# Conditioners without GpSimd, f16 routers, and a down product by tokens in a four-layer mixture kernel

### What is the reference?

```python
# conditioner of layers 0 and 3: 8 experts of 64 units, top 2, and a shared one of 128 units
logits = (x @ wt.T + repeat(g @ wg.T, s)) / 2
w = normalised top-2 of softmax(logits)
y_all = einsum('etm,emh->eth', leaky(x @ w_gate[e]) * (x @ w_up[e]), w_down)
y = sum over top 2 of w * y_all  +  leaky(x @ sw_gate) * (x @ sw_up) @ sw_down
# FFN of layer 3: 8 experts of 256 units, top 2
h = silu(x @ gate_w[e] + gate_b) * (x @ up_w[e] + up_b)
y = einsum('ne,ned->nd', probs, h @ down_w[e] + down_b)
```

### What does the change do?

Four things. (1) Conditioners: expert weighting moves from GpSimd to VectorE, the down product becomes one f32 product with `cond_down`, the lag falls from four steps to three, spreads are issued together after the up products, the weight halves are made by ScalarE and VectorE alone, and the part of the logits that comes from the condition is computed at the start of the kernel. (2) Routers of the conditioners and the dense FFNs run as three f16 products per tile, after the input's split. (3) Dummy products are put before and after the wait ahead of conditioner and dense FFNs (except at the first stage). (4) The last FFN's down product puts tokens on the partitions; VectorE adds it, weighted, into `sums` in one pass; biases come from a small product, and the sums are turned back at the end.

```diff
-COND_LAG = 4
+COND_LAG = 3
+            def keep_clock(n):
+                for _ in range(n):
+                    mm(psum[:, 6, :], ident16[:, 0:P], h_hi[:, 0, :], start=True, stop=True)
+            def condition_logits():
+                pe.wait_ge(cond_rep, 1)
+                for t in range(TILES):
+                    last = mm(psum[:, 3, 16 * t:16 * t + 16], nxt[0:64, t * P:(t + 1) * P],
+                              small[0:64, SMALL["cond0_wg"][0]:SMALL["cond0_wg"][0] + 16], start=True, stop=True)
+                last.then_inc(cond_mm, 1)
...
             def router(st):
+                pe.wait_ge(router_lo, 1)
+                pe.wait_ge(*s.at("split", 1))
                 for t in range(TILES):
-                    last = mm(o, src[:, t * P:(t + 1) * P], sm(f"{st}_router"), start=True, stop=not extra)
...
+                    mm(o, hi, router_half(0, st), start=True, stop=False)
+                    mm(o, hi, router_half(1, st), start=False, stop=False)
+                    last = mm(o, lo, router_half(0, st), start=False, stop=True)
...
# last FFN, TensorE
+                    if gated:
+                        for t in range(4):
+                            out = psum[:, 4 + half, t * P:(t + 1) * P]
+                            hi, lo = (h[:, j % RING, t * P:(t + 1) * P] for h in (h_hi, h_lo))
+                            mm(out, hi, w_hi[:, w0:w0 + P], start=c == 0 and t == 0, stop=False)
+                            mm(out, hi, w_lo[:, w0:w0 + P], start=False, stop=False)
+                            last = mm(out, lo, w_hi[:, w0:w0 + P], start=False,
+                                      stop=c == C - 1 and t == 3)
+                def bias_sums():
+                    for t in range(TILES):
+                        out = psum[:, 6 + t // 4, (t % 4) * P:(t % 4 + 1) * P]
+                        mm(out, wT_full[:, t * P:(t + 1) * P], b2_hi, start=True, stop=False)
+                        last = mm(out, wT_full[:, t * P:(t + 1) * P], b2_lo, start=False, stop=True)
+                def turn_sums():
+                    for t in range(TILES):
+                        last = pe.transpose(psum[:, 6 + t // 4, (t % 4) * P:(t % 4 + 1) * P], sums[:, t, :], ident)
...
# last FFN, VectorE: no accumulate, and weigh
+                    if gated:
+                        for t in range(4):
+                            a = sums[:, 4 * half + t, :]
+                            last = stt(a, psum[:, 4 + half, t * P:(t + 1) * P],
+                                       w_token[:, 4 * half + t, bass.ds(2 * i + slot, 1)], a, ALU.mult, ALU.add)
...
-                low_half(0, "up", 0)
                 split_input(st)
+                low_half(0, "up", 0)
...
# conditioner, TensorE
+                def down(j):
+                    pe.wait_ge(*s.at("prod" if j < 2 else "weighed", j + 1))
+                    mm(psum[:, 4 + half, :], cond_down[:, chunk, :], h32[:, j % RING, :], start=chunk == 0,
+                       stop=chunk == COND_CHUNKS - 1).then_inc(s["down"], 1)
+                for k in range(2, steps + COND_LAG):
+                    if k < steps:
+                        up(k)
+                    if k in COND_SPREAD:
+                        spread(st, first, end - first)
...
+                        down(k - COND_LAG)
# conditioner, VectorE
+                def product(k):
+                    chain.step(stt(gate, gate, 0.01, gate, ALU.mult, ALU.max))
+                    stt(h32[:, r, :], up, WSCALE ** -2, gate, ALU.mult, ALU.mult).then_inc(s["prod"], 1)
+                    if chunk:
+                        tt(h32[:, r, :], h32[:, r, :], wide[:, chunk - 1, half * HALF:(half + 1) * HALF], ALU.mult)
...
# stages, TensorE
+                if family(st) == "moe" and st != stages[0]:
+                    keep_clock(16 if st[:4] == "cond" else 4)
                 if family(st) != "norm":
                     ready(pe, st)
+                if family(st) == "moe" and st != stages[0]:
+                    keep_clock(5)
```

More of the change, by code:

```diff
@@ L216, in signals_of @@
         steps, n = ffn_steps(st), 1 if cond else EXPERTS // 2
-        wide = 8 if cond else 2 * EXPERTS
+        wide = 8 if cond else 4 if gated else 2 * EXPERTS
         second = 0 if cond else n
         outs = 0 if cond else 2 * EXPERTS
-        sums = max(outs - 1, 0)
-        return dict(logits=1, lg_sb=1, ex=1, w16=1, wT=1, wTsb=1, spread=wide, spread_sb=wide, split=1,
+        sums = 0 if gated else max(outs - 1, 0)
+        return dict(logits=1, lg_sb=1, ex=1, w16=1, wT=1, wTsb=1, spread=wide, spread_sb=2 if gated else wide, split=1,
+                    b2=16 if gated else 0, b2_hi=int(gated), b2_lo=int(gated),
                     w_dma0=16 * n, w_dma1=16 * second, w_hi0=2 * n, w_hi1=2 * second, w_split0=2 * n,
                     w_split1=2 * second,
-                    gate=steps if cond or gated else 0, up=steps, act=steps, hid=steps, down=steps, wtd=outs, acc=sums,
-                    rep=1 if cond else 0, weighed=steps - 2 if cond else 0,
-                    prod=steps if cond or gated else 0, high=steps if cond or gated else 0)
+                    gate=steps if cond or gated else 0, up=steps, act=steps, hid=0 if cond else steps, down=steps, wtd=outs, acc=sums,
+                    weighed=steps if cond else 0, down_w=int(cond),
+                    prod=steps if cond or gated else 0, high=steps if gated else 0)
     if family(st) == "route":
@@ L246 @@
 HOME_OF = {**{("route", n): "moe" for n in ("logits", "lg_sb", "ex", "up", "act", "hid", "down")},
-           **{("self", n): "att" for n in ("sc", "ex", "rsum", "p", "pt", "pt_sb", "pv")}}
+           **{("self", n): "att" for n in ("sc", "ex", "rsum", "p", "pt", "pt_sb", "pv", "zeroed", "k_sb", "wo")}}
 class Signals:
@@ L331, in build_program @@
         rel = tok
+        b2_rows32 = tok[:, 0, :]
+        b2_hi = tok[:, 1, 0:64].bitcast(F16)
+        b2_lo = tok[:, 1, 64:128].bitcast(F16)
+        w_token = tok[:, 2, 0:64].rearrange("p (t e) -> p t e", e=EXPERTS)
+        sums = nxt[:, :].rearrange("p (t d) -> p t d", d=P)
         relT = oT[0:16, 0:TOK]
@@ L342, in rw, with router_half @@
             return rows[0:p, at:at + width]
+        cond_stage = w_stage[:, 0:COND_COLS].rearrange("p (c k n) -> p c k n", k=3, n=P)
+        cond_hi = w_hi[:, 0:COND_COLS].rearrange("p (c k n) -> p c k n", k=3, n=P)
+        cond_lo = w_lo[:, 0:COND_COLS].rearrange("p (c k n) -> p c k n", k=3, n=P)
+        cond_down = bm[:, 0:COND_CHUNKS * P].rearrange("p (c n) -> p c n", n=P)
+        cond_logits = sm("relw1").rearrange("p (l n) -> p l n", l=2)
+        def router_half(k, st):
+            at = SMALL[f"{st}_router"][0] - SMALL["cond0_router"][0]
+            return router16[:, k, at:at + EXPERTS]
         ident = sm("ident")
@@ L370, in build_program @@
         out_done = sem("out_done")
+        router_hi, router_lo, cond_rep, cond_mm = (sem(n) for n in ("router_hi", "router_lo", "cond_rep", "cond_mm"))
         S, shared, count = {}, {}, {}
@@ L632, in self_attention @@
                     pool.tensor_tensor(o, e, w, ALU.mult).then_inc(s["p"], 1)
[L634 to L648, removed]
             def route(st):
@@ L783, in down @@
                     w0 = slot * 1024 + (n_up * C + c) * P
+                    if gated:
[6 more added lines that the diff above has]
+                                      stop=c == C - 1 and t == 3)
+                        last.then_inc(s["down"], 1)
+                        return
                     mm3(psum[:, 4 + half, :], (w_hi[:, w0:w0 + P], w_lo[:, w0:w0 + P]),
                         (h_hi[:, j % RING, :], h_lo[:, j % RING, :]), c == 0, c == C - 1).then_inc(s["down"], 1)
+                def bias_sums():
+                    pe.wait_ge(*s.at("wTsb", 1))
+                    pe.wait_ge(*s.at("b2_lo", 1))
+                    for t in range(TILES):
+                        out = psum[:, 6 + t // 4, (t % 4) * P:(t % 4 + 1) * P]
+                        mm(out, wT_full[:, t * P:(t + 1) * P], b2_hi, start=True, stop=False)
+                        last = mm(out, wT_full[:, t * P:(t + 1) * P], b2_lo, start=False, stop=True)
+                        if t % 4 == 3:
+                            last.then_inc(s["spread"], 1)
+                def turn_sums():
+                    for t in range(TILES):
+                        if t % 4 == 0:
+                            pe.wait_ge(*s.at("wtd", 2 * EXPERTS - 1 + t // 4))
+                        last = pe.transpose(psum[:, 6 + t // 4, (t % 4) * P:(t % 4 + 1) * P], sums[:, t, :], ident)
+                        if t % 4 == 3:
+                            last.then_inc(s["spread"], 1)
                 router(st)
@@ L790, in ffn @@
                     first = at["pieces"] * (k - at["spread"])
-                    pieces = iter(range(max(first, 0), min(max(first + at["pieces"], 0), 2 * EXPERTS)))
+                    pieces = iter(range(max(first, 0), min(max(first + at["pieces"], 0), 0 if gated else 2 * EXPERTS)))
```

(166 more changed lines are left out.)

47 lines of the change are left out of this document (19 added, 28 removed).

### Where does the old version spend its time?

One profiled execution on the slowest core, in us unless ns is written; L12 is line 12 of the kernel. 1 busy time (PEld: TensorE's weight loads), 2 busy tenths in 40 slices (PEclk: granted clock), 3 DMA queues, 4 the chain that ended last, 5 costly groups with the idle time before them and its releaser, 6 DMA issues. The chain is left out here.

```text
span 710.5 us, 10244 instructions
## 1 busy us (share of the span) xinstructions
PE 601.3 (85%) x2996; PEld 325.9 (46%) x2996; DVE 518.3 (73%) x1136; ACT 461.3 (65%) x860; POOL 156.6 (22%) x156
## 2 busy tenths in 40 slices
PE   4966794899988999979899877778999978688995
PEld 3424573567443444434574456643444453233332
DVE  3797654846066799984983268576899978777998
ACT  5645463358748999847468455348999835358763
POOL 2250767635100000055153302100000023300000
PEclk9995797899987999999899999989999969779999
DMA  8602121000020010100000000000010110000110
GB/s 332 225 1 89 46 47 53 1 0 1 1 94 30 31 60 30 60 0 1 0 1 1 0 1 0 1 30 31 31 60 30 56 46 0 0 23 23 50 40 30
DMA packets 10492, 27.67 MB, mean 39 GB/s; under 512 B 1888, under 2 KB 4192, under 8 KB 10192
## 3 DMA queue, kind: packets, MB, share of 16 engines
q1 hardware_dynamic: 9344, 24.02, 9.9%
q0 software_dynamic: 960, 1.97, 1.1%
q10 hardware_dynamic: 144, 1.15, 0.4%
HBM read 25.04 MB, written 2.10 MB: 38 GB/s over the span
## 5 line engine op out<-in xcount | busy, mean ns | idle before, releaser
L700 PE MATMUL psum<-in_hi,w_hi 128*128 128x512 f16 x264 | 105.5, 399 | 13.0 <-DVE h L1403 6.1
L701 PE MATMUL psum<-in_lo,w_hi 128*128 128x512 f16 x264 | 105.1, 398 | 0.0
L702 PE MATMUL psum<-in_hi,w_lo 128*128 128x512 f16 x264 | 104.5, 396 | 0.0
L1287 DVE TENSOR_TENSOR h_lo<-h,h_hi 128x512 f16<-128x512 f32 x128 | 86.9, 688 | 12.3 <-ACT h L1856 10.6
L1856 ACT ACTIVATE h<-psum,w_bias 128x512 f32<-128x512 f32 x128 | 87.1, 685 | 2.0 <-PE psum L702 1.6
L700 PE MATMUL psum<-h_hi,w_hi 128*128 128x512 f16 x180 | 70.4, 391 | 9.3 <-DVE h_lo L1410 7.7
L701 PE MATMUL psum<-h_lo,w_hi 128*128 128x512 f16 x180 | 70.3, 390 | 0.0
L702 PE MATMUL psum<-h_hi,w_lo 128*128 128x512 f16 x180 | 70.1, 389 | 0.0
L1854 ACT ACTIVATE h_hi<-psum,w_bias 128x512 f16<-128x512 f32 x80 | 55.2, 689 | 13.5 <-PE psum L702 11.7
L700 PEld LDWEIGHTS psum<-in_hi,w_hi 128*128 128x128 f16 x264 | 26.7, 101 | 51.4 <-issue 14.9
L1976 ACT ACTIVATE oT<-psum,small 64x512 f32<-64x512 f32 x64 | 43.5, 680 | 3.0 <-PE psum L957 1.7
(11 more groups left out here) (266 smaller groups left out, 1341.1 us busy)
## 6 DMA issues: line engine op xcount, KB each, us to landing
w_stage<-in_ffn_w SPq DMA_DIRECT2D x16, 514.5 KB, 3.4
w_stage<-in_ffn_w SPq DMA_DIRECT2D x8, 386.5 KB, 3.0
q<-in_ffn_w SPq DMA_DIRECT2D x6, 512.0 KB, 13.0
w_stage<-in_cond_w SPq DMA_DIRECT2D x2, 960.0 KB, 6.5
att_w<-in_att_w SPq DMA_DIRECT2D x1, 1120.0 KB, 11.2
att_w<-in_att_w ACTq DMA_DIRECT2D x1, 1120.0 KB, 5.2
vbd<-in_ffn_w SPq DMA_DIRECT2D x2, 512.0 KB, 15.7
small<-in_small SPq DMA_DIRECT2D x1, 578.0 KB, 3.5
```

Source lines behind the costliest of these rows:

```text
L700: mm(out, w[0], x[0], start=start, stop=False)
L701: mm(out, w[0], x[1], start=False, stop=False)
L702: return mm(out, w[1], x[0], start=False, stop=stop)
L1287: tt(h_lo[:, r, :], h32[:, r, :], h_hi[:, r, :], ALU.subtract).then_inc(s["hid"], 1)
```

### What were the times without the change?

| | |
|---|---|
| median of 3 runs (708.81 to 711.40) | 710.84 us |
| profiled execution: own time, span | 712.36 us, 710.5 us |
| busy PE, DVE, ACT, POOL | 601.3, 518.3, 461.3, 156.6 us |
| mean granted clock | 0.917 |
| late conditioner, residual ready to last output | 574.2 to 620.1 us |
| last FFN, from there to the end of VectorE's work | 620.1 to 708.1 us |
| weighted outputs on VectorE (`gate_wtd`), mean of one | 745 ns |
| running sum on VectorE (`nxt`), mean of one | 686 ns |

### What was predicted before the run?

The two conditioners and the last FFN were taken to decide; 711 less 10 (late conditioner), 9 (early one) and 3 (middle routers, clock) gave 689, the last FFN adding nothing. Predicted 690 us, range 681 to 700.

### Did it help?

Run time went down by 4.1%.

Over four runs of each kernel the changed one takes 681.5 us at the median (677.43 to 683.99) against 709.83 us: a ratio of 0.959, with a 95% interval of 0.954 to 0.965. That is 28.3 us less. The two profiled executions lie further apart, 710.5 us and 678.4 us of span, 32.1 us.

| stage | before, us | after, us | difference |
|---|---|---|---|
| start to the early conditioner's last output | 56.4 | 47.2 | -9.2 |
| routed FFN, layer 0 | 70.3 | 71.4 | +1.1 |
| layers 1 and 2, by their ends | | | -4.2 |
| late conditioner | 45.8 | 34.1 | -11.7 |
| ... residual ready to first leaky pass | 13.7 | 8.8 | -4.9 |

What follows compares the result with a forecast made beforehand.

Steps and rivals of the forecast that it cites:

- A conditioner step: Both conditioners: a step falls from 3.00 us to about 2.2; about 10 us saved late, 9 early.
- What the forecast named first as the reason: Late conditioner: GpSimd's 1.64 us weighting beside VectorE's leaky pass, which takes 1.76 us where other passes take about 0.69.
- The way to slower that the forecast named: Conditioners: TensorE at half clock makes a step 4.3 us, two times ten steps end near 728 us; slower 0.03.
- The router: Late conditioner's entry: VectorE's 4.83 us logits wait gives 4 us back through 24 short f16 products and no GpSimd load.
- The last FFN: Last FFN: TensorE needs 2.3 us a step; three pairs lose about 1 us each, first regains 2.5; bias and tail cancel.
- Middle layers and clock: Middle layers: their routers and the fuller clock may give 3 us.

### Why was the prediction right or wrong?

The forecast was 690 us in 681 to 700; 681.5 us was measured, faster as forecast and at the low edge of the range. **Main cause: the two conditioners, 21 us of the 32.1 us between the profiled executions. Two parts of the change make nearly all of that: the splitting pass on VectorE gone with the f32 down product (putting the split and the three-product form back alone costs 11 us), and the condition's eight f32 products out of each router (putting them back costs 8 to 10 us).** With the 3 us that GpSimd's part is worth below, the single prices add to a little more than the sum, so the parts overlap. The shorter lag of the down product and the bunched spreads were not put back alone.

**A conditioner step.** Forecast: 3.00 us a step become about 2.2, set by TensorE and VectorE alike. Measured: 2.15 us, set by TensorE (six f16 products 1.29, one f32 product 0.86); the two steps that share TensorE with the bunched spreads take 3.45 and 2.59. The late conditioner gained 6.8 us behind its entry, 11.7 with it, for 10 forecast; the early one 9.2, for 9. Size right. What the forecast named first as the reason was GpSimd's weight stretching VectorE's leaky pass. With the weight put back on GpSimd alone the leaky pass stretched again, to as much as 1.65 us, but steps stayed at 2.15 us, and the conditioners lost 3 us together. Before the change the step was VectorE's sum: a stretched leaky pass, the product and the split, with the next leaky pass right behind.

```profile
605.89 1.76 DVE L1401 SCALAR_TENSOR_TENSOR h<-gate_wtd 128x512 f32<-128x512 f32 x1
...
607.68 0.69 DVE L1403 SCALAR_TENSOR_TENSOR h<-psum,h 128x512 f32<-128x512 f32 x1
608.29 0.68 DVE L1410 TENSOR_TENSOR h_lo<-h,h_hi 128x512 f16<-128x512 f32 x1
...
608.89 1.76 DVE L1401 SCALAR_TENSOR_TENSOR h<-gate_wtd 128x512 f32<-128x512 f32 x1
```

With the split gone and the weight still on GpSimd a step took 2.15 us; with the split kept and the weight on VectorE it took 2.66. So the split is the larger part. The way to slower that the forecast named, a conditioner at half of TensorE's clock, did not come: from 574.5 us to the late conditioner's end the granted clock was 1.00. (Its price, near 728 us, is a little low by the forecast's own terms: twenty steps of 4.3 instead of 2.2 us add 42 us to 689, 731.)

A leaky pass that began 0.16 us into a 1.26 us GpSimd pass took 1.65 us, until 0.55 us past that pass's end; one beside no GpSimd pass took 0.68 us. The Trainium skill, "SBUF — State Buffer", section Terms, says that VectorE and GpSimd share a port pair, which one of them holds for a whole instruction while the other is blocked; the stretch agrees with that.

**The router.** Forecast: 4 us back at the late entry, from 24 short f16 products and the GpSimd load gone. Measured: 4.9 us, by another cause. With f32 routers put back the kernel took 679.5 us, no loss: VectorE had the logits 3.6 us after the residual instead of 3.0, since eight f32 products ran beside the input's split. What had made VectorE wait 4.83 us were sixteen f32 products, half of them for the condition: with these put back too, the kernel took 689.2 us and the wait was 4.90 us. The late entry before ran at a granted clock of 0.50 (574 to 583 us), where one such product took 0.52 us, so part of their price is the clock's. The diff shows that the condition's products no longer stand in the router; the forecast did not price it. That its 4 us came close is luck.

**The last FFN.** Forecast: twelve short products take 1.0 us a step instead of 0.65, TensorE then needs 2.3 us a step, three pairs lose 1 us each, the first pair regains 2.5, and the stage comes out even. This step failed, and it is the miss of 8 us. The twelve products take 0.67 us, 0.055 each; the price of 0.25 us for three came from the routed FFN, where three of the same size follow every 0.25 us. So TensorE needs 1.96 us a step and not 2.3; VectorE stayed the limit (15.39 of 16 us busy), and the loop gained 0.3 us a pair. The first pair gained 4.6 us, since sixteen spreads and their copies on ScalarE (9.6 us by the 597 ns of one) became two; the forecast of 2.5 was too small. The other 2.6 us of the 8 lie at the entry (1.6) and at the end. With the down product put back by features the kernel lost 7.5 us; in its trace the first pair took 23.8 instead of 17.7 us, and VectorE waited there 6.5 instead of 1.8 us for ScalarE's high halves.

**Middle layers and clock.** Forecast: 3 us from routers and a fuller clock. The profiled executions differ by 3.1 us there, but neither reason holds: without the dummy products the kernel took 678.7 us, with f32 routers 679.5, both no slower. The self-attention of layer 2 alone varied by 3 to 4 us between kernels that do the same there. What the 3 us are stays open, and that the size fits is luck.

**Where the range came out.** Between the traces, 19 us of conditioner were forecast and 21 measured, 3 and 3 in the middle, 0 and 8 in the last FFN: the time fell at the low edge of the range, half a microsecond inside it, by that one term.

### What carries over to other kernels?

Read which engine's sum makes a step before naming what stretches one pass: an f32 product that is slower on TensorE can pay by freeing a pass on VectorE. Look for products whose operands are known at the start inside a chain that the softmax waits for. And price a short product from rows with the same kind of operand, or give it a range; a doubled or halved clock matters only in stretches that TensorE ends.

### What did the runs show of the hardware?

A 128x128 f16 product with its own weight load came every 55 ns in the last FFN, but three of them every 0.25 us in the routed FFN. The expert weights there are addressed through registers, which may be the reason; that was not tried. A product of 8 columns with its 128x128 load came every 26 ns (24 in 0.63 us).

The Trainium skill, "TensorE: Matmul & The Clock Gate", section Back-to-back issue gap, gives about 56 ns for the isolated gap of a 128-column product and 81 ns for sustained pairs of load and product; the last FFN's rows agree with the first, though each product there has its load, and the routed FFN's 83 ns a product lie near the second.

In the run with the condition's products in the router TensorE waited 0.96 us for the residual (up to 570.0 us) and then showed no idle time. Even so the granted clock fell from 1.00 (571 to 573 us) to 0.53 (573 to 578 us), most of the stretch at the lower of its two levels, 1.2 GHz; a product of 8 f32 columns went from 0.32 to 0.52 us.
